# Gated cross-attention block: banks shared by narrow query tiles, and GpSimd rounds keys and spreads queries

## The chip, the cores and the metric

The kernel runs on one core of one Trainium2 chip. The metric is the device time of one execution in microseconds; it is quoted as the median of several runs. A profile is the record of one further execution, whose own time is given beside it.

## The reference

The inputs are x (8, 512, 256), a context of the same shape, and the weights of one attention layer and one mixture-of-experts layer; all arithmetic is float32. Cut to what is computed:

```python
x = x + tanh(g_xattn[0]) * attention(layernorm(x), ctx, ctx)     # 16 heads of 16 columns
x = x + tanh(g_ffn[0]) * ffn(layernorm(x))                       # 8 experts, 2 of them per token, and a shared one

# attention: q = x Wq^T + bq, k = ctx Wk^T + bk, v = ctx Wv^T + bv, each (8, 16, 512, 16)
QEr  = einsum('bhsd,ld->bhsl', q, Er)          # relative positions, Er (512, 16)
Srel = skew(QEr)                               # row r shifted left by 511 - r
attn = softmax(where(causal, (q k^T + Srel) / 4, -inf))
out  = attn v
# ffn: scores = softmax(x gate^T); top 2 of (scores + gate_b)
# per expert: h1 = x w1^T + b1; h3 = x w3^T + b3; y = swiglu(h1 * h3) w2^T + b2; sum weighted by scores
```

## The kernel before

The program has two parts, `attention` and `ffn`, one after the other; each gives every engine its own instruction list, and the lists meet at semaphores. The change lies in `attention` alone.

Work is cut into batches (8), stages and units. A stage is a group of HS = 4 heads (four stages a batch, 32 in all). A unit is one tile of 128 queries within a stage, numbered i = 0 to 3; as the mask is causal, unit i needs `WIDTH[i]` = 128 (i + 1) key columns. A unit has four steps, one per head h. The loop over batches is rolled; the 16 units in it are written out.

For one head of one unit the work goes through these stations. TensorE multiplies the queries by Er (`relative`, L636) into one of two banks pE; ScalarE copies that to E (`copy_e`, L364); SyncE stores E of all four heads to DRAM (`store`, L254) and loads it back skewed as R (`load`, L259); GpSimd masks the diagonal block of R (`mask`, L306). TensorE multiplies queries and keys (`products`, L642) into one of two banks pK; VectorE adds R, scales, and takes the row's extreme (`score`, L482) into S; ScalarE takes the exponential in place (`exponent`, L368). TensorE transposes S block by block (`turn`, L647) into one of two banks pT; VectorE copies that to PT (`copy_t`, L490). TensorE multiplies PT by the values (`sums`, L660) into pO; the values have a column of ones, so this yields the row sums too. VectorE copies pO (`copy_o`, L495), TensorE transposes it (`by_query`, L654, in a pT bank), VectorE inverts the row sums, divides, and adds to the residual X (`invert`, `divide`, `add`, L504 to L520).

These stations are staggered by hand. In unit n of the loop TensorE issues in step h:

```python
if h == 1: sums(b, n - 1)
pe.wait_ge(expd, u * HS + h + 1); turn(b, n, h)
if h == QUERY: by_query(b, n)          # QUERY = 2
products(cu, iu, h)                    # of unit n + 1
relative(ce, ie, h, 0)                 # of unit n + 5
```

and behind that, in some units, a piece of a projection into the bank pM for a later stage: keys in unit 1 (L629), queries in unit 2 (L627), values in unit 3 (`values`, L616), and in unit 0 of every second stage the transposes of the next batch's inputs. `turned` (L203) counts the transposes into pT in issue order, so that turn k waits until the bank of turn k - 2 has been copied; `ended` counts units.

Keys and queries are kept as a rounded high part and a low remainder, each in its own rows of one operand. For the keys ScalarE writes the rounded half twice (`evict` "k", L352, two instructions of 64 rows) and the unrounded keys xk once (L348); GpSimd subtracts (`split_k`, L287). For the queries ScalarE writes qhi and xq, VectorE makes qs (`split_q`, L474), and the 32 rows of each head are copied twice into a zeroed tile of their own: once by ScalarE (`place_q`, L358) and once by GpSimd (`place_q`, L296). TensorE waits for the split keys at the start of unit 3 (L718), and for the spread queries, two stages ahead, in the same place (L720).

## Time and profile before

| | |
|---|---|
| median of 3 runs | 1393.54 us (1393.46 to 1393.62) |
| the profiled execution | 1392.57 us |
| its span, first to last instruction | 1391.0 us |
| end of VectorE's work for attention | 772.6 us |
| first instruction of VectorE's part of the feed-forward | 779.4 us |

The span is counted from the first instruction of the profiled execution; the 1.6 us between span and time lie around it. An engine counts as busy while it executes, not while it waits for a semaphore or issues a transfer. TensorE's matmuls overlap one another, so that their durations add to more than the time they take; how long a piece takes is read from the start of one to the start of the next. Where a row ends in brackets, the engine stood idle that long before the instruction, and the name behind the arrow is what ended the wait.

### The profile page before, as it was taken

Reading aid. Unit: us, or ns where it says so; the run is one execution under the profiler, and the core shown is the slowest. Engines: PE = TensorE matmul, PEld = TensorE weight load, DVE = VectorE, ACT = ScalarE, POOL = GpSimd, SP = SyncE. Lnnn points to the kernel's source line nnn. Section 1 sums busy time; section 2 is a strip of 40 time slices with the busy share of each in tenths; the row PEclk is TensorE's granted clock in tenths of the full one; section 3 lists DMA queues with packets and bytes.
Section 4 is the critical chain, followed back from the end, with each engine's and each line's share of the span. In section 5 each row is a group of like instructions: output and inputs, shape, how many; then the busy total and the mean of one; then the engine's idle time right before and its main releaser. Section 6 shows DMA issues by size and latency. Waiting matters only on the chain. (4 is left out here: it accounts for less than half of the span.)

```text
span 1391.0 us, 33992 instructions
## 1 busy us (share of the span) xinstructions
PE 1245.6 (90%) x8515; PEld 864.8 (62%) x8516; DVE 1088.3 (78%) x3360; ACT 852.3 (61%) x1851; POOL 496.8 (36%) x610
## 2 busy tenths in 40 slices
PE   4599999999999999999999577998999999999995
PEld 2378777787777777777777344444555555555552
DVE  4488888888888888888888546687887777777774
ACT  1789888898888988889888434343223333333332
POOL 2223333333333333333333010578703344333333
PEclk9699999999999999999999899999999999999998
DMA  6558787877878778787787855335743333333332
GB/s 171 175 176 257 247 259 223 256 250 241 259 224 264 245 241 254 226 272 239 241 253 227 252 184 158 96 126 131 274 77 61 57 53 57 57 53 57 56 53 30
DMA packets 211326, 244.45 MB, mean 176 GB/s; under 512 B 25176, under 2 KB 171360, under 8 KB 211264
## 3 DMA queue, kind: packets, MB, share of 16 engines
q1 hardware_dynamic: 193280, 210.18, 49.5%
q0 software_dynamic: 17984, 33.67, 11.1%
q14 instruction: 51, 0.42, 0.1%
q8 instruction: 11, 0.18, 0.1%
HBM read 128.62 MB, written 115.18 MB: 175 GB/s over the span
## 5 line engine op out<-in xcount | busy, mean ns | idle before, releaser
L1456 PE MATMUL ph<-W,xT 128*128 (+1 forms) x824 | 390.3, 596 | 0.0
L371 ACT ACTIVATE S<-S,low 128x128 f32<-128x128 f32 (+3 forms) x515 | 288.4, 561 | 47.3 <-DVE low L486 36.1
L493 DVE COPY PT<-pT 128x384 f32<-128x384 f32 (+3 forms) x512 | 249.5, 487 | 37.2 <-PE pT L651 31.4
L651 PE MATMUL pT<-ident,S 128*128 128x128 f32 x1280 | 239.6, 285 | 17.0 <-DVE att L511 11.0
L486 DVE CUSTOM_DVE_ANT_0 S<-pK,R 128x128 f32<-128x128 f32 (+3 forms) x516 | 246.9, 479 | 3.8 <-PE pK L644 1.1
L366 ACT ACTIVATE E<-pE 128x128 f32<-128x128 f32 (+3 forms) x532 | 227.6, 430 | 31.8 <-PE pE L639 29.1
L311 POOL TENSOR_SCALAR_AFFINE_SELECT R<-R 128x512 f32<-128x512 f32 x130 | 82.8, 637 | 372.2 <-DMA R<-rel 371.5
L639 PE MATMUL pE<-er,qz 128*128 128x128 f32 (+3 forms) x532 | 178.9, 340 | 38.1 <-ACT E L366 30.9
L1456 PEld LDWEIGHTS ph<-W,xT 128*128 128x128 f32 x824 | 141.7, 192 | 100.2 <-issue 100.1
L644 PE MATMUL pK<-kz,qz 128*128 128x128 f32 (+3 forms) x516 | 202.9, 394 | 0.3 <-DVE low L486 0.3
L651 PEld LDWEIGHTS pT<-ident,S 128*128 128x128 f32 x1280 | 148.2, 144 | 76.2 <-DVE att L511 29.0
L1005 POOL DMA_INDIRECT out_dram<-y,add_idx x71 | 119.6, 1685 | 202.8 <-DMA out_dram<-y,add_idx 180.7
L1171 DVE TENSOR_TENSOR u<-ph,B 128x512 f32<-128x512 f32 x206 | 140.4, 688 | 65.3 <-PE ph L1456 58.6
L639 PEld LDWEIGHTS pE<-er,qz 128*128 128x128 f32 x532 | 103.4, 196 | 53.6 <-ACT E L366 42.3
L1065 ACT ACTIVATE aT<-pA 128x256 f32<-128x256 f32 x103 | 39.6, 384 | 154.5 <-PE pA L1488 154.5
L1057 ACT ACTIVATE xT<-pX 128x256 f32<-128x256 f32 x103 | 39.6, 384 | 140.1 <-PE pX L1452 140.1
L304 POOL CAST qz<-qs 32x512 fp32r<-32x512 f32 x130 | 79.1, 608 | 99.0 <-DVE qs L479 74.3
L1496 PEld LDWEIGHTS pY<-W2T,aT 128*128 128x128 f32 x412 | 75.7, 191 | 58.8 <-issue 37.9
L1496 PE MATMUL pY<-W2T,aT 128*128 (+1 forms) x412 | 106.9, 382 | 0.6 <-ACT aT L1065 0.6
L644 PEld LDWEIGHTS pK<-kz,qz 128*128 128x128 f32 x516 | 102.8, 199 | 0.5 <-DVE low L486 0.5
L294 POOL TENSOR_TENSOR kz<-xk,kz 64x512 fp32r<-64x512 f32 x66 | 84.3, 1278 | 43.4 <-ACT xk L348 37.1
L667 PE MATMUL pO<-PT,V 128*32 128x128 f32 x2592 | 98.4, 279 | 1.4 <-DVE PT L493 0.6
(165 smaller groups left out, 1965.7 us busy)
## 6 DMA issues: line engine op xcount, KB each, us to landing
rel<-E SPq DMA_DIRECT2D x33, 1024.0 KB, 4.9
R<-rel SPq DMA_DIRECT2D x33, 1024.0 KB, 6.2
rel<-E SPq DMA_DIRECT2D x33, 768.0 KB, 4.1
R<-rel SPq DMA_DIRECT2D x33, 768.0 KB, 6.8
rel<-E SPq DMA_DIRECT2D x33, 512.0 KB, 4.3
R<-rel SPq DMA_DIRECT2D x33, 512.0 KB, 5.1
scratch<-in_L_ffn_w_dram SPq DMA_DIRECT2D x40, 256.0 KB, 3.6
xrow<-slot_rows SPq DMA_DIRECT2D x71, 128.0 KB, 2.0
```

Source lines behind the costliest of these rows:

```text
L366: nc.scalar.activation(E[i][:, h, :], pE[h % 2][:, 0:WIDTH[i]], ACT.Copy).then_inc(e_out, 1)
L371: nc.scalar.activation(s, s, ACT.Exp, bias=low[i][:, h:h + 1], scale=-1.0).then_inc(expd, 1)
L486: nc.vector.tensor_tensor_reduce(out=S[i][:, h, :], in0=pK[h % 2][:, 0:WIDTH[i]], in1=R[i][:, h, :], scale=-SCALE, scalar=-MASKED, op0=ALU ...
L493: nc.vector.tensor_copy(PT[n % 2][:, h, 0:i + 1, :], place(n, h)[:, 0:i + 1, :]).then_inc(t_out, 1)
L639: nc.tensor.matmul(pE[h % 2][:, 0:w], qz[c % STAGES][h][:, P * i:P * i + P], er[:, SEQ - w:SEQ], start=True, stop=True).then_inc(e_mm, 1)
L644: nc.tensor.matmul(pK[h % 2][:, 0:w], qz[c % STAGES][h][:, P * i:P * i + P], kz[c % 2][h // 2][:, 0:w], start=True, stop=True).then_inc(k_ ...
L651: last = nc.tensor.transpose(place(n, h)[:, j, :], S[i][:, h, j * P:(j + 1) * P], ident[:])
L667: last = nc.tensor.matmul(pO[ROWS * h:ROWS * (h + 1), 0:P], V[c % 2][:, j, h, :], PT[n % 2][:, h, j, :], start=(j == 0), stop=(j == i))
L1005: nc.gpsimd.indirect_dma_start(out_rows, bass.IndirectOffsetOnAxis(add_idx[:, par:par + 1], axis=0), y[par][:], None, compute_op=ALU.add). ...
L1171: return nc.vector.tensor_tensor(out, a, b, op)
L1456: return nc.tensor.matmul(ph[k][:], xT[k][:, c, :], W13[:, e, c, at:at + F2], start=(c == 0), stop=(c == KD - 1))
L1496: last = nc.tensor.matmul(pY[:, 0:D], aT[:, c, :], W2[:, e_before, c, :], start=(c == 0), stop=(c == KD - 1))
```

## The change

- A bank of pE or pT is 512 columns wide. A unit of width 128 now puts its four heads into one bank, a unit of width 256 two heads (`SHARE = [4, 2, 1, 1]`). So a stage has 11 copies of E and 11 copies of PT instead of 16 each. In unit 0 all four heads are turned in step 1; in unit 1 two in step 0 and two in step 2.
- The sums of the four units of a stage stand side by side in pO; copy, transposes back, inversion, division and addition happen once a stage, in unit 0 of the next stage, four times as wide.
- The values are made for two stages at once, in unit 3 of stages 1 and 3.
- ScalarE no longer rounds the keys nor spreads the queries in the loop. GpSimd rounds the keys from xk ahead of each subtraction and makes both copies of the queries.
- In DRAM a row of `rel` holds the four heads side by side, so a store or load moves 128 rows of 4 x WIDTH elements instead of 512 rows of WIDTH. What runs over from the next head into a skewed row is masked.

The core of the diff:

```diff
-        V = [sb(f"V{i}", [P, TB, HS, VW]) for i in range(2)]
+        V = [sb(f"V{i}", [P, TB, 2 * HS, VW]) for i in range(2)]
-        rel = [[nc.dram_tensor(f"rel{c}_{i}", [HS, P, WIDTH[i]], F32) for i in range(TB)]
+        rel = [[nc.dram_tensor(f"rel{c}_{i}", [P, HS * WIDTH[i]], F32) for i in range(TB)]
         def tasks(c, i):
+            if i == 3 and c % 2 == 0:
+                return []
-        TURNS = HS + 1
+        COPIED = 4
+        SHARE = [4, 2, 1, 1]
+        FILLS = sum(HS // s for s in SHARE)
+        ahead_of = [sum(HS // s for s in SHARE[:i]) for i in range(TB)]
+        TURNS = (FILLS + 1) * STAGES
+        def heads(i, h):
+            return range(h, h + SHARE[i]) if h % SHARE[i] == 0 else range(0)
+        def turn_heads(i, h):
+            return (range(HS) if h == 1 else range(0)) if i == 0 else heads(i, h)
+        def filled(b, n, h):
+            return FILLS * (STAGES * b + n // TB) + ahead_of[n % TB] + h // SHARE[n % TB]
 # SyncE
-                sp.wait_ge(e_out, (UNITS * b + n) * HS + HS)
-                sp.dma_start(rel[c % 2][i][:].rearrange("h p w -> p h w"), E[i][:]).then_inc(e_dram[n % 2], 16)
+                sp.wait_ge(e_out, filled(b, n, HS - 1) + 1)
+                sp.dma_start(rel[c % 2][i][:], E[i][:].rearrange("p h w -> p (h w)")).then_inc(e_dram[n % 2], 16)
 # GpSimd, split_k and place_q
+                    nc.gpsimd.tensor_copy(k[hi, :], xk[hi, :]).then_inc(k_high, 1)
+                    pool.wait_ge(k_high, 2 * s + j + 1)
                     nc.gpsimd.tensor_tensor(k[lo, :], xk[hi, :], k[hi, :].bitcast(F32), ALU.subtract).then_inc(k_split, 1)
...
+                nc.gpsimd.tensor_copy(qz[c % STAGES][h][r, :], qs[r, :].bitcast(F32)).then_inc(q_split, 1)
+                pool.wait_ge(q_split, HS * s + h + 1)
                 nc.gpsimd.tensor_copy(qz[c % STAGES][h][o, :], qs[r, :].bitcast(F32)).then_inc(q_other, 1)
 # ScalarE
-                elif w == "k":
-                    for j, r in enumerate((UPPER, LOWER)):
-                        nc.scalar.activation(kz[c % 2][j][r, :], pM[r, :], ACT.Identity, bias=bk[r, c:c + 1]).then_inc(k_high, 1)
-                nc.scalar.activation(E[i][:, h, :], pE[h % 2][:, 0:WIDTH[i]], ACT.Copy).then_inc(e_out, 1)
+                nc.scalar.activation(E[i][:, hs[0]:hs[-1] + 1, :].rearrange("p h w -> p (h w)"),
+                                     bank(n, hs[0])[:, 0:len(hs) * WIDTH[i]], ACT.Copy).then_inc(e_out, 1)
-            for h in range(HS):
-                place_q(2, h, 2)
...
-                            evict("k", (c + 1) % STAGES, number(b, c, 1, "k"))
                             evict("xk", (c + 1) % STAGES, number(b, c, 1, "k"))
...
-                        if h >= 2 and i == 3:
-                            for head in (2 * h - 4, 2 * h - 3):
-                                place_q(c + 3, head, STAGES * b + c + 3)
 # VectorE
-                nc.vector.tensor_copy(oT[:], pO[:, 0:P]).then_inc(o_out, 1)
+                nc.vector.tensor_copy(oT[:], pO[:].rearrange("p (t q) -> p t q", t=TB)).then_inc(o_out, 1)
...
-                        if h == 1:
+                        if h == 1 and i == 0:
                             copy_o(b, n - 1)
-                        copy_t(b, n, h)
-                        if h == QUERY:
-                            invert(b, n)
-                        if h == QUERY + 1:
-                            add(b, n)
+                        if turn_heads(i, h):
+                            copy_t(b, n, turn_heads(i, h))
+                        if h == QUERY and i == 0:
+                            invert(b, c)
+                        if h == QUERY + 1 and i == 0:
+                            add(b, c)
...
-                        if h == 2 and i == 3:
+                        if h == 2 and i == 3 and c % 2:
                             evict("v", (c + 1) % STAGES, number(b, c, 3, "v"))
...
-                        if h == QUERY:
-                            divide(b, n)
+                        if h == QUERY and i == 0:
+                            divide(b, c)
...
+                    dve.wait_ge(av, ended(b, n - 1))
 # TensorE
-                n = HS * DH
+                n = 2 * HS * DH
...
-                        last = nc.tensor.matmul(pO[ROWS * h:ROWS * (h + 1), 0:P], V[c % 2][:, j, h, :], PT[n % 2][:, h, j, :],
+                        last = nc.tensor.matmul(pO[ROWS * h:ROWS * (h + 1), i * P:(i + 1) * P], V[c // 2][:, j, c % 2 * HS + h, :], PT[n % 2][:, h, j, :],
...
-                        pe.wait_ge(expd, u * HS + h + 1)
-                        turn(b, n, h)
-                        if h == QUERY:
-                            by_query(b, n)
+                        if turn_heads(i, h):
+                            pe.wait_ge(expd, u * HS + turn_heads(i, h)[-1] + 1)
+                            turn(b, n, turn_heads(i, h))
+                        if h == QUERY and i == 0:
+                            by_query(b, c)
...
-                        pe.wait_ge(e_out, (UNITS * b + ne) * HS + h - 1)
-                        relative(ce, ie, h, 0)
+                        if heads(ie, h):
+                            pe.wait_ge(e_out, filled(b, ne, h) - 1)
+                            relative(ne, heads(ie, h))
```

## Rows read from the trace of the kernel before

**Rows 1.** The page, busy us (share of the span) and instructions per engine.

```profile
PE 1245.6 (90%) x8515; PEld 864.8 (62%) x8516; DVE 1088.3 (78%) x3360; ACT 852.3 (61%) x1851; POOL 496.8 (36%) x610
```

**Rows 2.** Busy time by stretch, in the loop: start:end, length, per engine, clock, DMA.

```profile
380.00:480.00 100.00, 92.92 (x893) 76.55 (x892) 85.87 (x309) 88.12 (x188) 34.80 (x46) 1.00 0.78 245
```

**Rows 3.** Timeline of VectorE: start, us, engine, line, operation; first and last query split.

```profile
89.36 0.75 DVE L479 SCALAR_TENSOR_TENSOR qs<-qhi,low_rows,xq 128x512 fp32r<-128x512 f32 x1
...
766.87 0.75 DVE L479 SCALAR_TENSOR_TENSOR qs<-qhi,low_rows,xq 128x512 fp32r<-128x512 f32 x1
```

**Rows 4.** Waits from 200 to 800 us: who for whom, total us, times, longest.

```profile
PEld pT L651 <- DVE att L511: 23.5, 71, 0.8
PE pE L639 <- ACT E L366: 21.9, 26, 0.9
```

**Rows 5.** Timeline of TensorE over an odd and an even stage.

```profile
304.75 0.60 PE L651 MATMUL pT<-ident,S 128*128 128x128 f32 x4
...
306.92 1.05 PE L620 MATMUL pM<-wvT,ctxT 128*128 128x64 f32 x8
307.81 0.61 PE L651 MATMUL pT<-ident,S 128*128 128x128 f32 x4
...
315.20 0.44 PE L651 MATMUL pT<-ident,S 128*128 128x128 f32 x2 [0.57 <-DVE att L511]
...
320.25 0.55 PE L651 MATMUL pT<-ident,S 128*128 128x128 f32 x3
...
321.87 0.50 PE L639 MATMUL pE<-er,qz 128*128 128x512 f32 x1 [0.84 <-ACT E L366]
...
322.75 0.65 PE L667 MATMUL pO<-PT,V 128*32 128x128 f32 x16
323.32 0.55 PE L651 MATMUL pT<-ident,S 128*128 128x128 f32 x3
...
324.17 0.61 PE L612 MATMUL pM<-xnT,wqT 128*128 128x128 f32 x4
324.61 0.49 PE L651 MATMUL pT<-ident,S 128*128 128x128 f32 x3
...
327.21 0.60 PE L651 MATMUL pT<-ident,S 128*128 128x128 f32 x4
...
336.57 0.44 PE L651 MATMUL pT<-ident,S 128*128 128x128 f32 x2 [0.23 <-DVE att L511]
...
341.61 0.55 PE L651 MATMUL pT<-ident,S 128*128 128x128 f32 x3
```

**Rows 6.** Timeline of ScalarE in unit 2 of the odd stage.

```profile
318.83 1.39 ACT L354 ACTIVATE kz<-pM,bias_k 64x512 fp32r<-64x512 f32 x2 [0.37 <-PE pM L612]
```

**Rows 7.** Timeline of GpSimd in the same unit.

```profile
320.80 0.64 POOL L311 TENSOR_SCALAR_AFFINE_SELECT R<-R 128x512 f32<-128x512 f32 x1 [1.49 <-DMA R<-rel]
321.60 2.63 POOL L294 TENSOR_TENSOR kz<-xk,kz 64x512 fp32r<-64x512 f32 x2 [0.16 <-POOL R L311]
```

**Rows 8.** Groups by line and shape, 200 to 800 us: count, busy us, mean ns, idle.

```profile
L493 DVE COPY PT<-pT 128x512 f32<-128x512 f32 x106 | 73.0, 689 | 6.6 <-PE pT L651 6.6
L497 DVE COPY oT<-pO 128x128 f32<-128x128 f32 x105 | 30.5, 291 | 39.4 <-PE pO L667 36.9
L304 POOL CAST qz<-qs 32x512 fp32r<-32x512 f32 x106 | 64.5, 609 | 74.7 <-DVE qs L479 54.5 <-POOL qz L304 14.2 <-POOL R L311 5.9
```

**Rows 9.** Timelines of VectorE and GpSimd at one moment of unit 0.

```profile
336.83 0.72 DVE L519 SCALAR_TENSOR_TENSOR X<-att,tanh_g,X 128x64 f32 x1
336.86 0.61 POOL L304 CAST qz<-qs 32x512 fp32r<-32x512 f32 x1 [0.26 <-POOL qz L304]
```

**Rows 10.** Timelines: ScalarE before the loop, VectorE behind it.

```profile
64.78 2.57 ACT L362 ACTIVATE qz<-qs 32x512 fp32r<-32x512 f32 x4
...
772.34 0.28 DVE L519 SCALAR_TENSOR_TENSOR X<-att,tanh_g,X 128x64 f32<-128x64 f32 x1
...
779.44 10.55 DVE L1118 BATCH_NORM_STATS2 act_out<-X 128x6 f32<-128x256 f32 x32 [6.81 <-PEq L76]
```

More of the change, by code:

```diff
@@ L189, in parts, with bank, finished @@
                 blocks = {"k": ([0, 1], [2, 3], [], []), "v": ([], [0, 1], [2, 3], []), "q": ([0], [1], [2], [3])}
-                w = tasks(c, i)[0]
-                return [(w, blocks[w][h])] if blocks[w][h] else []
+                return [(w, blocks[w][h]) for w in tasks(c, i) if blocks[w][h]]
             return [(w, range(TB)) for w in tasks(c, i) if int(w[-1]) == h - 1]
         QUERY = 2
-        TURN = {h: h + (h > QUERY) for h in range(HS)}
-        TURN["o"] = QUERY + 1
-        TURNS = HS + 1
-        assert UNITS % 2 == 0
+        COPIED = 4
[3 more added lines that the diff above has]
+        TURNS = (FILLS + 1) * STAGES
+        assert TURNS % 2 == 0 and FILLS * STAGES % 2 == 0
+        def heads(i, h):
[4 more added lines that the diff above has]
+            return FILLS * (STAGES * b + n // TB) + ahead_of[n % TB] + h // SHARE[n % TB]
         def turned(b, n, h):
-            return TURNS * (UNITS * b + n + 1) + TURN[h]
+            before = (FILLS + 1) * (n // TB)
+            if h == "o":
+                return TURNS * b + before + 1
+            return TURNS * b + before + ahead_of[n % TB] + h // SHARE[n % TB] + (n % TB > 0)
         def place(n, h):
             return pT[turned(0, n, h) % 2]
+        def bank(n, h):
+            return pE[filled(0, n, h) % 2]
+        def finished(b, c):
+            return STAGES * b + c + 2
         def ended(b, n):
@@ L508, in divide @@
[L508 to L519 removed]
+                return place(n, turn).rearrange("p t (h d) -> p (t h) d", h=HS)
@@ new lines, in invert, with divide @@
+            def invert(b, c, turn="o"):
+                dve.wait_ge(t_mm, turned(b, TB * c, turn) + 1)
+                nc.vector.reciprocal(rsum[:], by_query(TB * c, turn)[:, :, DH]).then_inc(inv_done, 1)
+            def divide(b, c, turn="o"):
+                dve.wait_ge(inv_done, finished(b, c - 1))
+                dve.wait_ge(x_done, finished(b, c - 1))
+                nc.vector.tensor_tensor(att[:].rearrange("p t h d -> p (t h) d"), by_query(TB * c, turn)[:, :, 0:DH],
+                                        rsum[:].rearrange("p (n a) -> p n a", a=1).broadcast_to([P, TB * HS, DH]),
+                                        ALU.mult).then_inc(t_out, 1)
@@ L520, in add @@
+            def add(b, c, turn="o"):
+                dve.wait_ge(t_out, turned(b, TB * c, turn) + COPIED)
+                first, p = (TB * b if c else (TB * b + TILES - TB) % TILES), (c - 1) % STAGES
+                x = X[:, bass.ds(first, TB), HS * DH * p:HS * DH * (p + 1)]
+                nc.vector.scalar_tensor_tensor(x, att[:].rearrange("p t h d -> p t (h d)"), tanh_g[:, 0:1], x,
                                                ALU.mult, ALU.add).then_inc(x_done, 1)
@@ L596, in _ @@
             add(BATCH, 0, 0)
-            dve.wait_ge(x_done, ended(BATCH, 0))
+            dve.wait_ge(x_done, finished(BATCH, 0))
         @block.tensor
@@ L634, in task, with relative @@
                 return transposes([src[:, t4, k * P:(k + 1) * P] for t4 in range(TB)])
-            def relative(c, i, h, u):
+            def relative(n, hs):
+                c, i = n // TB, n % TB
                 w = WIDTH[i]
-                nc.tensor.matmul(pE[h % 2][:, 0:w], qz[c % STAGES][h][:, P * i:P * i + P], er[:, SEQ - w:SEQ],
-                                 start=True, stop=True).then_inc(e_mm, 1)
+                for k, h in enumerate(hs):
+                    last = nc.tensor.matmul(bank(n, h)[:, k * w:(k + 1) * w], qz[c % STAGES][h][:, P * i:P * i + P],
+                                            er[:, SEQ - w:SEQ], start=True, stop=True)
+                last.then_inc(e_mm, 1)
             def products(c, i, h):
@@ L710, in _ @@
                 products(0, 0, h)
-            pe.sem_inc(t_mm, TURNS)
+            pe.wait_ge(t_out, 3)
+            for i in range(TB - 1):
+                for h in range(HS):
+                    nc.tensor.matmul(pO[ROWS * h:ROWS * (h + 1), i * P:(i + 1) * P], V[1][:, 0, HS + h, :], PT[1][:, h, 0, :],
+                                     start=True, stop=True)
             with nc.Fori(0, BATCH, engines=[mybir.EngineType.PE], hint_back_edge=True) as b:
```

102 lines of the change are left out of this document (48 added, 54 removed).

## The prediction

> **What bounds the kernel now.** I read the page first: the program's span is 1391.0 us with TensorE busy for 90% of it, VectorE 78%, ScalarE 61%, GpSimd 36% [rows 1]. Then the busy time by stretch: inside the attention loop all three of the large engines are near full (TensorE 92.9, ScalarE 88.1, VectorE 85.9 of 100 us) while GpSimd has 34.8, at granted clock 1.00 [rows 2]. The change touches this loop alone, so next its period. One VectorE instruction, the split of the queries, runs once a stage; 32 of them lie between the first and last row shown, that is (766.87 - 89.36) / 31 = 21.86 us a stage [rows 3]; 32 stages make some 700 of the 1391 us. The waits say where TensorE stands still: 21.9 us in 26 stages for ScalarE's copy of E, and its weight loads 23.5 us for VectorE's division, which keeps a transpose bank [rows 4]. Last, TensorE's own order of work, unit by unit (a unit is one query tile; the row that begins each unit is its first transposes) [rows 5]. An odd stage: units 3 and 0 together 304.75 to 315.20 = 10.45, unit 1 5.05, unit 2 6.96. An even stage: 327.21 to 336.57 = 9.36, then 5.04 for unit 1. So TensorE's queue is the bound, with a hole in unit 2 and, in unit 0, a chain through VectorE.
>
> **The change, part by part, per stage.**
>
> *Unit 2.* Its first step takes 320.25 to 323.32 = 3.07; the next three take (327.21 - 323.32) / 3 = 1.30 each. The first also holds the 16 sums that the others lack, 323.32 - 322.75, which is under 0.6, so 1.9 would be due: 1.2 are lost. The row at 321.87 shows it: TensorE idle 0.84 until ScalarE has copied E [rows 5]. ScalarE is late because it has just rounded the keys, two instructions of 1.39 together [rows 6]. These two are removed, so the hole closes; the narrow copies of E that are merged and the four 32-row copies of the queries (2.57 for four in the row of the prologue [rows 10]) leave ScalarE too, which is then some 4 us a stage lighter. One transpose of sums leaves the unit as well, 0.1. Gain 1.3 (0.8, the idle time alone, to 1.4).
>
> *Unit 1.* Here TensorE waits for the division to free a bank; divisions in units 1 to 3 vanish, as one now serves the stage. The weight loads' wait of 23.5 / 26 = 0.9 a stage over all units [rows 4] bounds it. I take 0.35 (0 to 0.9), as only a third falls in this unit.
>
> *Units 3 and 0.* The values were made every stage, eight TensorE instructions of 64 columns in 307.81 - 306.92 = 0.89, twice. Four instructions of 128 columns take 324.61 - 324.17 = 0.44 [rows 5], 0.11 each, as at 64. So twice the columns cost the same, and values for two stages at once take 1.78 in the odd stage and nothing in the even one. VectorE then limits the even unit 3: four 512-wide copies at 0.69 [rows 8] and the split at 0.75 [rows 3] are 3.5 before its scores, against 5.0 - 1.78 for TensorE; I let 0.5 of the 1.78 return (0 to 1.3). Unit 0 now carries what four units shared: one 512-wide copy of the sums, 0.69 for 0.29 [rows 8], and one wide reciprocal, division and add. No row shows these at their new width; each lies between its present length and a 512-wide copy. Most of it stands beside TensorE's sums and projections; I charge 0.1 (0 to 1). Even stage: 1.78 - 0.5 - 0.1 = 1.2. Odd stage: the 0.1 against a transpose saved, so 0.
>
> The sum: odd 0 + 0.35 + 1.3 = 1.65, even 1.2 + 0.35 + 1.3 = 2.85, mean 2.25; times 32 = 72 us.
>
> *GpSimd.* It gains, a stage, four 32-row copies and two 64-row roundings. The first cost 0.609 [rows 8]; the second isn't in the trace: between that 0.61 and the key subtraction of 2.63 / 2 = 1.3 [rows 7]. I take 0.61, since it too has one input and 512 elements. GpSimd's 34.8 of 100 us are 7.6 a stage; with six more operations of 0.61 they are 11.3 in a stage of some 19.6, 58%, so it is no bound by sum; its lateness matters in one place. TensorE waits at the start of unit 3 for the split keys. In the trace GpSimd masks tile 0 at 320.80, splits until 321.60 + 2.63 = 324.23 [rows 7], and unit 3 begins at 327.21 [rows 5]: slack 2.98. The roundings with a hand-off of 0.2 each add 1.6 (to 3.0), and units 1 and 2 now end 1.65 earlier. That leaves -0.3 (to -1.7), but the mask waits for a load whose E copies are now finished after the third step of a unit, not its fourth, about 1 us sooner. I take 0.1 late, 3 us in all (0 to 1.7 a stage, 54 us). The spread of the queries has two further units before TensorE asks for it. The longer rows in DRAM move the same bytes; the transfers matter only through this mask, so they are priced with it.
>
> *The ends.* Before the loop ScalarE sheds the 2.57 of query copies that stand ahead of its first exponential [rows 10]: 3 us. Behind it VectorE is done at 772.62, yet the next part begins at 779.44 [rows 10]: the last load is issued after the last E copy, which moves from the end of unit 3 to its start. I take 4 of those 6.8 us. Together 7 (0 to 9).
>
> Total 72 - 3 + 7 = 76. The profiled execution took 1392.6, so 1316.6; the median of the runs stands 1.0 above it: 1318.
>
> A rule against the change: VectorE's add took 0.72 at 336.83, while a GpSimd cast ran from 336.86 to 337.47 [rows 9]; its usual length is 0.28 [rows 10]. The Trainium skill (SBUF — State Buffer, "Who interferes with whom") says that a VectorE instruction with two SBUF inputs and a GpSimd instruction that reads SBUF exclude each other for the whole instruction. By that rule, with which this row agrees, the add and the query split may each lose a cast; the price is rival B, worked out from rows.
>
> **The rivals.**
>
> A, the key split comes last: the roundings cost as much as the subtraction and the load of R doesn't land sooner, so TensorE stands at each unit 3. Price 1.7 x 32 = 54, less the 3 already in: 1369 in full, 1345 at half. For it: the slack is used up on paper. Against: GpSimd waits for that load now, so it can move.
>
> B, VectorE is held by GpSimd's extra reads: the add and the query split each wait out one cast of 0.61, 2 x 0.61 x 32 = 39: 1357. For it: [rows 9]. Against: only two instructions a stage have two SBUF inputs, and TensorE's projections follow both.
>
> C, slower: unit 0 becomes a serial chain. TensorE turns all four heads there at once, after the last exponential, VectorE copies a full bank of sums, TensorE turns four blocks back, VectorE inverts, divides, adds. If none of it is covered, unit 0 grows by 0.4 for the copy, 3 x 0.69 for the other three and 0.6 for the four-block transpose (the length in the row at 304.75) = 3.1. Against 2.25 saved elsewhere that is 0.85 x 32 = 27 lost, 20 with the ends: 1413. It decides from 2.25 + 7 / 32 = 2.5 us of growth. Against it: unit 0 has the smallest TensorE load, and VectorE scores the next tile meanwhile.
>
> D, more is freed than I count: nothing of the 1.78 returns (0.5 x 16 = 8) and the divisions' whole wait goes (0.55 x 32 = 18): 1292.
>
> **How the numbers follow.** Forecast 0.66, A 0.15, B 0.06, C 0.05, D 0.08. The forecast's own terms reach from 1300 to 1338. The range takes in D and A to a little past half: 1290 to 1350, leaving out C, B and the rest of A. A change under 0.2% (2.8 us) couldn't be told from none. Faster: all but C and a few in which A and B add up, 0.93; same 0.02; slower 0.05.
>
> **What would show it.** The split of the queries should recur after some 20.8 and 18.5 us in turn. The wait of TensorE for E should be gone, and the values stand in every other stage with the length of two of today's pieces. A is right if TensorE waits at unit 3 for GpSimd's key subtraction; B if the add or the split is often over 0.6; C if unit 0 exceeds 7 us with VectorE and TensorE waiting by turns. I am wrong if the period stays above 21 us, or if a line of the feed-forward part, which no edit touches, moves by more than a few us.

## The result, and the profile after

The changed kernel takes 1350.91 us (median of 4 runs, 1348.66 to 1354.77) against 1393.5 before: ratio 0.9701, 95% interval 0.9676 to 0.9726. It is 42.6 us faster, where 75 were forecast, and 0.9 us above the range. The profiled execution took 1348.66 us, its span is 1346.9. Some executions fall into a slower state with a lower granted clock; the ratios leave them out, and only the GpSimd part alone had any, two of ten.

The page of the changed kernel, busy time by engine, beside [rows 1]:

```profile
PE 1207.2 (90%) x8286; PEld 844.4 (63%) x8287; DVE 1029.5 (76%) x2800; ACT 714.2 (53%) x1485; POOL 615.6 (46%) x806
```

ScalarE has shed 138 us and GpSimd taken 119; VectorE lost 59. Busy time in the same 100 us of the loop as [rows 2], same columns:

```profile
380.00:480.00 100.00, 93.30 (x946) 79.22 (x944) 81.92 (x248) 73.45 (x148) 54.20 (x77) 1.00 0.74 258
```

ScalarE fell from 88 to 73, so it is no longer near full, yet VectorE only fell from 86 to 82 and TensorE stays at 93. The changed kernel's timeline of VectorE: first and last query split in the loop (they answer to [rows 3]) and the first instruction of the feed-forward part:

```profile
82.58 0.75 DVE L500 SCALAR_TENSOR_TENSOR qs<-qhi,low_rows,xq 128x512 fp32r<-128x512 f32 x1
...
720.03 0.75 DVE L500 SCALAR_TENSOR_TENSOR qs<-qhi,low_rows,xq 128x512 fp32r<-128x512 f32 x1
...
735.54 0.75 DVE L1157 BATCH_NORM_STATS2 act_out<-X 128x6 f32<-128x256 f32 x2 [3.40 <-PEq L76]
```

They divide the gain. The first split comes 6.8 us earlier. The 31 periods fell from 21.86 to (720.03 - 82.58) / 31 = 20.56, which is 40.1 us. From the last split to the feed-forward part it is 15.51 where it was 12.57 (766.87 to 779.44, [rows 3, 10]): 2.9 lost. The rest keeps its length within 0.2. The sum is the 44.1 by which the span shrank.

The changed kernel's waits from 200 to 740 us (engine, operand and line that waited, for whom, total us, times, longest), beside [rows 4]:

```profile
ACT S L396 <- DVE low L507: 130.2, 153, 2.2
DVE PT L514 <- PE pT L680: 63.6, 96, 1.0
PEld pK L672 <- DVE low L507: 28.9, 51, 1.1
PE pK L672 <- DVE low L507: 18.4, 39, 1.0
```

Both waits of [rows 4] are gone. In their place TensorE waits for VectorE's scores (`low`), ScalarE too, and VectorE waits for TensorE's transposes: the two engines wait by turns. The changed kernel's timeline of TensorE over two stages shows where; the first row of each unit answers to [rows 5]:

```profile
306.16 0.60 PE L680 MATMUL pT<-ident,S 128*128 128x128 f32 x4
...
308.54 1.11 PE L645 MATMUL pM<-wvT,ctxT 128*128 128x128 f32 x8
...
311.28 0.48 PE L672 MATMUL pK<-kz,qz 128*128 128x128 f32 x2
...
312.47 1.08 PE L699 MATMUL pO<-PT,V 128*32 128x128 f32 x32 [0.47 <-DVE PT L514]
...
315.92 0.65 PE L680 MATMUL pT<-ident,S 128*128 128x128 f32 x4 [0.23 <-ACT S L396]
...
320.53 0.49 PE L680 MATMUL pT<-ident,S 128*128 128x128 f32 x3
321.25 0.50 PE L672 MATMUL pK<-kz,qz 128*128 128x512 f32 x1 [0.23 <-DVE low L507]
...
322.93 0.55 PE L680 MATMUL pT<-ident,S 128*128 128x128 f32 x3
...
326.70 0.60 PE L680 MATMUL pT<-ident,S 128*128 128x128 f32 x4
...
330.39 0.31 PE L672 MATMUL pK<-kz,qz 128*128 128x128 f32 x1
331.65 0.39 PE L672 MATMUL pK<-kz,qz 128*128 128x256 f32 x1 [0.96 <-DVE low L507]
...
336.31 0.60 PE L680 MATMUL pT<-ident,S 128*128 128x128 f32 x4
...
341.01 0.49 PE L680 MATMUL pT<-ident,S 128*128 128x128 f32 x3
```

Units 3, 0, 1 and 2 of the stage with values begin at 306.16, 311.28, 315.92 and 320.53; those of the next, where unit 0 turns the inputs, at 326.70, 330.39, 336.31 and 341.01. Unit 0 has no transposes in its first step, so units 3 and 0 are cut, in both kernels, at the last product that TensorE issues in unit 3 (128x128; in the row of 311.28 it is merged with the first of unit 0). Two stages, in us, with the gain on their mean:

| unit | before | changed | gain forecast | gain measured |
|---|---|---|---|---|
| 3 | 5.03, 5.03 | 5.12 (values), 3.69 | 0.6, 3 and 0 together | 0.63 |
| 0 | 5.42 (inputs), 4.33 | 4.64, 5.92 (inputs) | | -0.40 |
| 1 | 5.05, 5.04 | 4.61, 4.70 | 0.35 | 0.39 |
| 2 | 6.96, 6.95 | 6.17, 6.22 | 1.3 | 0.76 |
| stage | | | 2.25 | 1.38 |

So unit 0 pays back most of what unit 3 gains, and unit 2 gives little over half. Each stage costs the same 20.5, since the short unit 3 stands before the long unit 0. Over all 31 periods the gains are 0.17 for units 3 and 0 together, 0.38 and 0.75: together 1.30.

Two places in the changed kernel's timeline of VectorE show what it does there. Ahead of unit 2 and, after the dots, in unit 3:

```profile
320.03 0.69 DVE L514 COPY PT<-pT 128x512 f32<-128x512 f32 x1 [0.75 <-PE pT L680]
320.64 0.55 DVE L507 CUSTOM_DVE_ANT_0 S<-pK,R 128x384 f32<-128x384 f32 x1
...
329.23 0.69 DVE L514 COPY PT<-pT 128x512 f32<-128x512 f32 x1 [0.94 <-PE pT L680]
...
330.04 0.75 DVE L500 SCALAR_TENSOR_TENSOR qs<-qhi,low_rows,xq 128x512 fp32r<-128x512 f32 x1
330.71 0.69 DVE L514 COPY PT<-pT 128x512 f32<-128x512 f32 x1
331.31 0.28 DVE L507 CUSTOM_DVE_ANT_0 S<-pK,R 128x128 f32<-128x128 f32 x1
```

VectorE stands 0.75 and 0.94 us for a transpose, then does the queued work one piece behind the other, and TensorE, which stood for nothing meanwhile, stands for a score: the product at 321.25 needs the bank that the score of 320.64 empties, and that of 331.65 the bank of the score at 331.31.

The key split of GpSimd in the changed kernel, beside [rows 7]:

```profile
321.15 0.63 POOL L343 TENSOR_SCALAR_AFFINE_SELECT R<-R 128x512 f32<-128x512 f32 x1 [2.10 <-DMA R<-rel]
322.04 0.60 POOL L321 CAST kz<-xk 64x512 fp32r<-64x512 f32 x1 [0.25 <-POOL R L343]
...
324.86 1.28 POOL L323 TENSOR_TENSOR kz<-xk,kz 64x512 fp32r<-64x512 f32 x1
```

The rounding costs 0.60, as taken, and the split ends at 326.14, 0.56 us before unit 3 (0.35 to 1.9 over all stages).

### The profile page after: what moved, and what is told of

It reads as the page before. It is cut to its first block and busy times, and to the rows that moved or that the text cites. A ratio compares the mean times of both kernels' runs of the same rounds, so it can differ in the third digit from the quotient of the medians.

```text
span 1346.9 us, 32212 instructions
## 1 busy us (share of the span) xinstructions
PE 1207.2 (90%) x8286; PEld 844.4 (63%) x8287; DVE 1029.5 (76%) x2800; ACT 714.2 (53%) x1485; POOL 615.6 (46%) x806
## 3 DMA queue, kind: packets, MB, share of 16 engines
q1 hardware_dynamic: 91136, 210.18, 46.9%
## 5 line engine op out<-in xcount | busy, mean ns | idle before, releaser
L514 DVE COPY PT<-pT 128x512 f32<-128x512 f32 (+1 forms) x352 | 224.9, 639 | 84.1 <-PE pT L680 79.6
L507 DVE CUSTOM_DVE_ANT_0 S<-pK,R 128x128 f32<-128x128 f32 (+3 forms) x516 | 242.3, 479 | 5.7 <-PE pK L672 3.6
L672 PE MATMUL pK<-kz,qz 128*128 128x128 f32 (+3 forms) x516 | 198.8, 391 | 23.7 <-DVE low L507 23.7
L680 PE MATMUL pT<-ident,S 128*128 128x128 f32 x1280 | 203.1, 278 | 7.2 <-ACT S L396 3.7
L1044 POOL DMA_INDIRECT out_dram<-y,add_idx x71 | 116.3, 1638 | 204.1 <-DMA out_dram<-y,add_idx 130.4
L390 ACT ACTIVATE E<-pE 128x512 f32<-128x512 f32 (+1 forms) x364 | 198.6, 547 | 7.5 <-PE pE L666 4.6
L666 PE MATMUL pE<-er,qz 128*128 128x128 f32 (+3 forms) x532 | 145.6, 326 | 8.6 <-ACT qz L403 4.7
L672 PEld LDWEIGHTS pK<-kz,qz 128*128 128x128 f32 x516 | 96.8, 190 | 42.1 <-DVE low L507 37.0
L666 PEld LDWEIGHTS pE<-er,qz 128*128 128x128 f32 x532 | 89.2, 193 | 14.4 <-ACT qz L403 9.5
L1020 POOL DMA_INDIRECT slot_rows<-ring,slot_idx x64 | 66.6, 1040 | 64.7 <-DVE slot_idx L1309 46.3
```

Source lines behind the costliest of these rows:

```text
L390: nc.scalar.activation(E[i][:, hs[0]:hs[-1] + 1, :].rearrange("p h w -> p (h w)"), bank(n, hs[0])[:, 0:len(hs) * WIDTH[i]], ACT.Copy).then ...
L507: nc.vector.tensor_tensor_reduce(out=S[i][:, h, :], in0=pK[h % 2][:, 0:WIDTH[i]], in1=R[i][:, h, :], scale=-SCALE, scalar=-MASKED, op0=ALU ...
L514: nc.vector.tensor_copy(PT[n % 2][:, h:h + len(hs), 0:i + 1, :], place(n, h)[:, 0:len(hs) * (i + 1), :].rearrange("p (h j) q -> p h j q", ...
L666: last = nc.tensor.matmul(bank(n, h)[:, k * w:(k + 1) * w], qz[c % STAGES][h][:, P * i:P * i + P], er[:, SEQ - w:SEQ], start=True, stop=True)
L672: nc.tensor.matmul(pK[h % 2][:, 0:w], qz[c % STAGES][h][:, P * i:P * i + P], kz[c % 2][h // 2][:, 0:w], start=True, stop=True).then_inc(k_ ...
L680: last = nc.tensor.transpose(place(n, h)[:, k * (i + 1) + j, :], S[i][:, h, j * P:(j + 1) * P], ident[:])
```

## The experiments

Theory 1, in most of the expectations: VectorE's pace and the order in its queue hold unit 0 and the start of unit 2. Rivals: GpSimd's added work, ScalarE, the merged values. Ratios are to runs of the kernel before on the same chip; the changed kernel's is 0.9701.

**The added GpSimd work left out.** This kernel leaves out the rounding of the keys and GpSimd's first copy of each query head.

```
-  nc.gpsimd.tensor_copy(k[hi, :], xk[hi, :])        # keys
-  nc.gpsimd.tensor_copy(qz[c % STAGES][h][r, :], qs[r, :].bitcast(F32))
+  pool.sem_inc(q_split, 1)
```

> The changed kernel with GpSimd's added copies left out: inside the loop and before it, the rounding of the keys and the first of the two query copies are not made, so their rows hold zeros; the semaphores are still raised. Theory 1, VectorE has become the pace: its queue (copy of the turned block, score, and in unit 0 the wide operations) and its standing idle behind TensorE's sums in step 1 cost the missing 0.9 us a stage; GpSimd has no part in it, so the time stays within 0.5% of the changed kernel, 1344 to 1357 us, and the period at 20.5. Theory 2, GpSimd's added reads hold VectorE up or its lateness holds TensorE up: most of the missing 30 us returns, 1315 to 1335 us, the period nearer 19.7.

Measured: 1350.0 us, 0.9703 (0.9681 to 0.9726), 20.56 a stage as in the changed kernel. GpSimd's added work costs nothing that shows in the changed kernel, which ends rivals A and B there.

**ScalarE evicts the turned inputs.** The two copies of unit 0 (0.69 each) go from VectorE's queue to ScalarE's.

```
 # vector:
-  if h in (1, 2) and i == 0 and c in (1, 3): evict(tasks(c, i)[h - 1], ...)
 # scalar, same step: the same line, as an activation with Copy
```

> The changed kernel with the two 512-wide copies of the turned inputs in unit 0 of every second stage moved from VectorE to ScalarE, which stands idle there. Theory 1: VectorE loses 2 x 0.61 us in 16 units, and the unit that holds them (5.92 long) comes down by 0.5 to 1.2: 1331 to 1343 us. Theory 2: those copies read PSUM and are not what GpSimd holds up: no change, 1347 to 1355.

Measured: 1339.66, 0.9611 (0.9589 to 0.9633), 11 us less. The unit 0 with inputs falls from 5.92 to 5.39, which is 8.5 us in 16 stages; the others stay within 0.06. The stretch behind the last split is 2.8 shorter. Theory 1 holds for this unit.

**Unit 0's turn ahead of the sums.** On TensorE and VectorE the turn, the copy and the product go before the sums of the step.

```
 # tensor (on vector, copy_o moves in the same way)
-  if h == 1: sums(b, n - 1)        # ahead of turn
+  if h == 1: sums(b, n - 1)        # behind products and relative
```

> The changed kernel with one thing reordered: in step 1 of each unit TensorE issues the transposes, products and E's matmuls first and the sums of the unit before behind them; VectorE takes its copy and score there before the copy of the sums. Theory 1: VectorE's idle time behind the sums (0.94 in unit 3, 0.33 to 0.5 in unit 0, 0.4 to 0.8 in unit 2) is mostly filled, and 0.5 to 1.5 us a stage come back: 1303 to 1335 us. Theory 2: order on TensorE doesn't matter, 1345 to 1355. It would be slower (above 1355) if the copy of the sums, now later, holds up the transposes back in unit 0.

Measured: 1373.49, 0.9858 (0.9839 to 0.9877), 23 us more than the changed kernel: both theories missed, and the case that the expectation names as the slower one came, though not by that wait alone. Its timeline of TensorE, at the turn of unit 0 and at the transposes back:

```profile
323.97 0.65 PE L680 MATMUL pT<-ident,S 128*128 128x128 f32 x4 [1.19 <-ACT S L396]
...
326.56 0.66 PE L688 MATMUL pT<-ident,oT 128*128 128x128 f32 x4 [0.81 <-DVE oT L520]
```

The sums had covered the wait for the last exponential; without them TensorE stands for it, 0.7 and 1.19 us by turns, and then for the copy of the sums, which now comes later. The order given was the better one.

**Shared banks alone.** ScalarE rounds the keys and copies the queries, as before the change; the rest is the changed kernel.

```
 # scalar gets back:  evict("k", ...) and place_q(c + 3, head, ...)
 # gpsimd loses:      tensor_copy to kz, first tensor_copy to qz
```

> The changed kernel without its GpSimd part: ScalarE rounds the keys and makes the first query copies as before, GpSimd only what it did before; shared banks, wide operations of unit 0 and values for two stages stay. By the prediction's own step the hole in unit 2 comes back with 1.3 us a stage and the first exponentials are 2.6 us later: 1380 to 1396. Theory 1: the hole is partly VectorE's now, so less comes back, 0.3 to 1.0 us a stage: 1360 to 1382. If GpSimd's added work costs more than ScalarE's relief brings: below 1350.

Measured: 1420.04, 1.0199 (1.018 to 1.0217): 28 us slower than before, which neither theory had. Its timeline of TensorE, in units 2 and 0:

```profile
348.89 0.50 PE L677 MATMUL pE<-er,qz 128*128 128x512 f32 x1 [0.88 <-ACT E L394]
...
361.79 0.65 PE L691 MATMUL pT<-ident,S 128*128 128x128 f32 x4 [1.05 <-ACT S L400]
```

The hole of unit 2 is back, and unit 0, which now turns all heads after the last exponential, stands for ScalarE as well. Unit 0 with inputs takes 7.0 us, unit 2 7.3 to 7.6.

**The GpSimd part alone,** in the kernel before, whose narrow tiles keep their own banks.

```
 # kernel before
+ pool:   tensor_copy(k[hi, :], xk[hi, :]); first tensor_copy to qz
- scalar: evict("k", ...) and place_q(c + 3, head, ...)
```

> The kernel before with only its GpSimd part: key rounding and the copies of the queries go from ScalarE to GpSimd, the banks of the narrow tiles stay as they were. Theory 1 (two bounds that hide one another: ScalarE's rounding and VectorE's single steps each hold the stage; freeing one shows the other): the wait of TensorE for ScalarE's exponentials goes from the list, units 3 and 0 lose some 0.5 us a stage, units 1 and 2 stay at 5.04 and 6.95, so 1393 - 32 x 0.5 = 1377, 1365 to 1388. Theory 2 (the parts add up without touching one another): the changed kernel gained 42.6 us and the shared banks alone lost 28 us, so the GpSimd part alone would be worth 69 us: 1324, 1315 to 1335.

Measured: 1398.24 over all ten executions, ratio 1.0026 (0.9999 to 1.0054): nothing gained. Both theories missed. In half the stages unit 2 falls from 6.95 to 5.85, as the hole is gone; in the other half it is 6.8 to 8.5. Its first step is short in all of them, as here from one turn to the next (timeline of TensorE):

```profile
336.76 0.55 PE L650 MATMUL pT<-ident,S 128*128 128x128 f32 x3
...
338.72 0.55 PE L650 MATMUL pT<-ident,S 128*128 128x128 f32 x3
```

That is 1.96, against 3.07 before and 2.40 in the changed kernel. So in the old order of VectorE's queue no other wait stood behind the hole; the wait of 321.25 comes with the shared banks. What makes unit 2 long is its end. Timelines of GpSimd and then of TensorE there:

```profile
339.20 0.63 POOL L317 TENSOR_SCALAR_AFFINE_SELECT R<-R 128x512 f32<-128x512 f32 x1 [3.08 <-DMA R<-rel]
```

```profile
344.52 0.65 PE L650 MATMUL pT<-ident,S 128*128 128x128 f32 x4 [1.76 <-POOL kz L297]
```

This is rival A, in a kernel that it was not written for. The mask comes 339.20 - 336.76 (where unit 2 begins) = 2.4 us into the unit, in the changed kernel 0.6 (321.15 - 320.53); so the keys are late by 1.76 and not early by 0.56. In the late half of the stages SyncE issues that load of R 1.2 us into unit 1, and the mask starts 6.3 us later (median); in the same stages of the changed kernel it is 0.9 and 3.9. So the load that makes GpSimd's work free is issued 0.3 us sooner, and some 2.4 us of the gain lie between issue and mask. The queue moved the same megabytes, in less than half the packets (the DMA queue of this kernel, then of the changed one):

```profile
q1 hardware_dynamic: 193280, 210.18, 48.9%
q1 hardware_dynamic: 91136, 210.18, 46.9%
```

That the longer rows in DRAM do this is likely but not shown, as no run changes them alone. The clock adds to the cost (this kernel's busy time behind the stand; the last three columns are granted clock, DMA share, GB/s):

```profile
344.50:350.00 5.50, 5.48 (x47) 5.03 (x48) 2.75 (x8) 1.64 (x5) 1.17 (x2) 0.60 0.92 295
```

Up to the end of this stand the granted clock is 1.00; behind it it is 0.60 in the mean of the stretch; from 346.5 to 355.0 it is 0.50, the lower of its two levels (1.2 of 2.4 GHz), and the unit that follows takes 8.66 us for 5.08. So it went in 6 of the 15 late stages, at 0.56 to 0.74 and 6.6 to 8.7 us; in the other nine the clock stayed at 1.00. An estimate from these units: 13 us of the time are the clock, so the GpSimd part alone would otherwise have gained some 10. With the single parts at +28 and +4 us and both together at -43, the gain still needs both.

**The second pair turned a step earlier** in unit 1, so that its copy doesn't stand for the key projection.

```
+  if i == 1: return {0: range(0, 2), 1: range(2, HS)}.get(h, range(0))
```

> The changed kernel with the second pair of heads of unit 1 turned one step earlier, so that VectorE's eviction of it no longer stands behind the key projection's turn on TensorE. Theory 1 (unit 2 opens late because VectorE comes out of unit 1 late with that pair: the score that unit 2's first key product waits for, 0.23 us, and the steps before it): unit 2 falls from 6.17 to some 5.7 us, time 1351 - 32 x 0.4 = 1338, 1330 to 1343. Theory 2 (VectorE's sum of work in units 1 and 2 decides, not its order): 1351, 1346 to 1356, unit 2 gives what unit 1 takes.

Measured: 1361.9, 0.9781 (0.9758 to 0.9804), 11 us more. A miss: unit 2 rose to 6.34 and unit 1, in half the stages, to 5.16. Its timeline of TensorE, at the second turn of unit 1 and in the first step of unit 2:

```profile
302.42 0.65 PE L682 MATMUL pT<-ident,S 128*128 128x128 f32 x4 [0.44 <-DVE PT L516]
...
326.62 0.50 PE L668 MATMUL pE<-er,qz 128*128 128x512 f32 x1 [0.17 <-ACT E L392]
```

The earlier turn stands for VectorE's copy of the block before it, which is the larger part of the loss. In unit 2 the first product starts 0.45 us behind the turn instead of 0.72, as theory 1 had it, but then the next one stands for ScalarE: a second wait right behind the one that was shortened.

**ScalarE copies the sums** (0.69 on VectorE).

```
-  vector: if h == 1 and i == 0: copy_o(b, n - 1)
+  scalar: nc.scalar.activation(oT[:], pO[:]..., ACT.Copy)
```

> The changed kernel with the wide copy of the sums (0.69 us on VectorE) on ScalarE. Theory 1 (VectorE's pace sets unit 0 of each stage): VectorE reaches the turned tiles 0.6 us earlier in unit 0, the unit without inputs falls from 4.64 to some 4.3, that with inputs from 5.92 to some 5.5: 1351 - 32 x 0.35 = 1340, 1333 to 1345. Theory 2 (in unit 0 the exponentials of ScalarE are late next, as when the turns were put ahead of the sums): the copy delays an exponential by its own time, TensorE stands for it, 1351 to 1372.

Measured: 1349.39, 0.9692 (0.9676 to 0.9708): the same. Unit 0 keeps 4.60 and 5.88. Theory 1 as "VectorE has too much work" falls: 0.69 us less of it there saves nothing, because VectorE waits there for TensorE in any case: its waits for transposes rose from 63.6 to 91.0 us. Theory 2 doesn't show either: TensorE's waits for exponentials stay as they were, and it stands 0.2 to 0.3 us for ScalarE's copy in half the stages. What counts is which piece stands ahead of a piece that TensorE needs.

**The values in every stage** at 64 columns, as before the change; nothing else is undone.

```
-  if i == 3 and c % 2 == 0: return []
-  bias = bv[:, HS * DH * c:HS * DH * (c + 2)]
+  bias = bv[:, HS * DH * c:HS * DH * (c + 1)]
```

> The changed kernel with the values made at 64 columns in every stage, as before the change, in place of 128 columns in every second one (one counted semaphore step on TensorE and VectorE stands in for the unit without values). Theory 1 (a products' run of some 0.95 us and its eviction lie on TensorE's turn in unit 3): every second stage gets 1.2 us back, 16 x 1.2 = 19 us: 1370, 1363 to 1376. Theory 2 (what unit 3 saves, unit 0 gives back, since VectorE is late there whatever unit 3 does): 1351 to 1358, with unit 0 behind each unit 3 shorter by what unit 3 is longer.

Measured: 1348.99, 0.9686 (0.967 to 0.9702): the same. Its timeline of TensorE (starts of unit 3, of the values, of units 0 and 1):

```profile
331.11 0.60 PE L681 MATMUL pT<-ident,S 128*128 128x128 f32 x4
...
333.50 1.05 PE L646 MATMUL pM<-wvT,ctxT 128*128 128x64 f32 x8
...
336.14 0.47 PE L673 MATMUL pK<-kz,qz 128*128 128x128 f32 x2
...
341.22 0.60 PE L681 MATMUL pT<-ident,S 128*128 128x128 f32 x4
```

The values of 64 columns cost 1.05 for eight instructions, those of 128 in the changed kernel 1.11: half of this work did vanish from TensorE. But unit 3 is 5.03 here against 3.69 there, and unit 0 is 5.08 against 5.92: of 1.34 us, 0.84 are given back at once; the other unit 0 gives back 0.17 more (4.47 against 4.64). A stage is 20.72 against 20.56, so the merge is worth some 5 us in the loop, and the stretch behind the last split, 5.2 us shorter for a reason told below, takes that away.

**The query split one step earlier,** into the 0.94 us in which VectorE stands.

```
+  if h == 1 and i == 3: split_q(...)      # ahead of copy_t
   if turn_heads(i, h): copy_t(b, n, turn_heads(i, h))
   ...
-  if h == 1 and i == 3: split_q(...)      # behind the score
```

> The changed kernel with VectorE's split of the queries (0.75 us) moved ahead of the copy of unit 3's second turn, where VectorE stands 0.94 to 0.99 us for TensorE. Theory 1 (unit 0 is long because VectorE enters it late, with work that could have stood in that hole): the unit 0 with inputs falls from 5.92 to some 5.2 us, that without from 4.64 to some 4.3, together 0.5 us a stage: 1351 - 32 x 0.5 = 1335, 1328 to 1341. Theory 2 (unit 0 is held by its own chain of sums, turn, copy, score and exponential, whenever VectorE enters it): 1351, 1347 to 1355.

Measured: 1342.98, 0.9635 (0.9606 to 0.9665), 8 us less. Its timeline of VectorE:

```profile
329.06 0.75 DVE L500 SCALAR_TENSOR_TENSOR qs<-qhi,low_rows,xq 128x512 fp32r<-128x512 f32 x1
```

and of TensorE, behind it in unit 0:

```profile
331.70 0.39 PE L672 MATMUL pK<-kz,qz 128*128 128x256 f32 x1 [0.30 <-DVE low L507]
```

TensorE's 0.96 is 0.30, and the unit 0 with inputs fell from 5.92 to 5.25, as theory 1 had it. The other kept its 4.64: half the expected gain. No instruction was taken away, only one put into a hole.

**The third score ahead of the copy** in unit 1 (in VectorE's queue, `score` before `copy_t` at step 2).

```
+  if turn_heads(i, h) and (i, h) != (1, 2): copy_t(...)
   score((i + 1) % TB, h, u + 1)
+  if (i, h) == (1, 2): copy_t(...)
```

> The changed kernel with VectorE's third score of unit 1 put ahead of the copy of the second turned pair, which stands 0.75 us for the key projection. Theory 1 (unit 2 opens late because that score frees its first product bank late): unit 2 falls from 6.17 to some 5.75 us and unit 1 keeps its 4.65: 1351 - 32 x 0.4 = 1338, 1332 to 1343. Theory 2 (what unit 2 gains another wait of TensorE takes back, as when the pair was turned earlier): 1351, 1347 to 1362.

Measured: 1347.47, 0.967 (0.965 to 0.969), not told from the changed kernel. By the trace unit 2 is 5.91 in half the stages and 6.20 in the others: a part of the step is due to this order.

**The three together,** and **with the eviction of the values behind the last score of unit 3.**

```
-  if h == 2 and i == 3 and c % 2: evict("v", ...)
+  if h == 3 and i == 3 and c % 2: evict("v", ...)
```

> The changed kernel with the turned inputs evicted by ScalarE (11 us by its own run), the split one step earlier and the third score ahead of the copy. Theory 1 (three places at which TensorE stands for VectorE, each its own): 1351 - 11 - 16 - 13 = 1311, 1303 to 1322. Theory 2 (one lateness of VectorE, from which each of the three takes the same): 1327 to 1340.

> As the three together, and the eviction of the values (0.69 us) one step later, behind the last score of unit 3, so that the copy that the sums wait for (0.47 us of TensorE in every second stage) comes earlier. Theory 1 (that wait ends with VectorE's queue): 16 x 0.4 = 6 us less than the three together. Theory 2 (the eviction then stands ahead of the copy of the sums and takes it back): within 2 us of the three together.

Measured: 1323.4, 0.95 (0.9468 to 0.9533), and 1318.05, 0.9468 (0.9446 to 0.949). The first lies between its two theories: the single gains, 11 + 8 + 3, make 22 and it gained 27, with unit 2 at 5.91 in both stages and unit 0 at 4.64 and 4.73. They add up, at smaller sizes than expected. The second is 5 us less, but its loop shows only 2 of them and the stretch behind its last split 1.5. The last kernel's splits of the queries:

```profile
82.65 0.75 DVE L503 SCALAR_TENSOR_TENSOR qs<-qhi,low_rows,xq 128x512 fp32r<-128x512 f32 x1 [0.27 <-ACT xq L383]
...
693.15 0.75 DVE L503 SCALAR_TENSOR_TENSOR qs<-qhi,low_rows,xq 128x512 fp32r<-128x512 f32 x1
```

(693.15 - 82.65) / 31 = 19.69 a stage, against 21.86 before: 2.17 gained where the forecast for the change alone was 2.25. So most of the missing gain was kept back by what stands ahead in VectorE's queue (three of the four moves change the order, one takes work away), and this version beats both kernels. That the two figures come so near is in part luck: units 3 and 0 gain 0.84 where 0.6 was forecast, unit 2 0.92 where it was 1.3.

**TensorE's program 24 and 96 steps longer** ahead of the loop, for the end of the span.

```
+  for _ in range(24):            # 96 in the second
+      pe.sem_inc(hold, 1)
   with nc.Fori(0, BATCH, engines=[mybir.EngineType.PE], ...) as b:
```

> The changed kernel with 24 semaphore steps more in TensorE's program ahead of the batch loop. Theory 1 (the 3.55 us that TensorE stands behind the loop go by where in its program the loop ends): that stretch changes to another size or goes, the loop itself stays at 20.53 us a stage; 1347 to 1352. Theory 2 (the stretch belongs to the sums behind the loop, whatever their place): it stays at 3.1 to 3.7 us, time 1351 plus at most 1.

> The changed kernel with 96 semaphore steps more in TensorE's program ahead of the batch loop. Theory 1: the stretch behind the loop differs from 3.55 us by over 1 us, or from that of the kernel with 24 steps more; 1346 to 1353. Theory 2: it stays at 3.1 to 3.7 us, time 1351 plus some 3 (96 steps at some 30 ns).

Measured: 1347.95, 0.9686 (0.967 to 0.9702), and 1359.13, 0.976 (0.9742 to 0.9777). Behind the end of its loop the changed kernel has a long stand of TensorE, amid the last sums, marked `issue` (it waits for nothing that the profile shows):

```profile
726.96 1.93 PE L699 MATMUL pO<-PT,V 128*32 128x128 f32 x30 [3.55 <-issue]
```

With 24 or 96 steps more it is gone, and the last split comes 10.46 us before the feed-forward part instead of 15.51. Theory 1 holds for the place. The other runs agree: the stand is there, 2.7 to 3.7 us long, in all ten versions above whose TensorE program differs from the changed kernel's in its order at most, and missing in the kernel before, in the GpSimd part alone and with the values in every stage, whose programs have another length. The Trainium skill ("Runtime: NRT & Kernel Launch", section "Instruction fetch mechanics") says that an engine's program is refilled in blocks of 256 instructions, mostly hidden, and that a taken branch to a place outside the two blocks held makes it wait; a stand that comes and goes with the program's length agrees with it, but 2.7 to 3.7 us are not hidden. No run shows the refill itself.

The two longer kernels have a stand in the first pass of the loop in its place, 2.67 us and

```profile
79.21 0.58 PE L672 MATMUL pK<-kz,qz 128*128 128x256 f32 x1 [13.66 <-issue]
```

This one is the added steps themselves, which lie in it (all instructions of their line, first with 24, then with 96; the last times are the first and last start):

```profile
L750 PEldq EVENT_SEMAPHORE  x24: 51/51/51, 63.9 to 67.5; - x24
L750 PEldq EVENT_SEMAPHORE  x96: 51/51/51, 64.1 to 78.7; - x96
```

They start some 0.15 us apart, (78.7 - 64.1) / 95, where the expectation took 0.03. For 72 steps that is 11 us, and the second kernel takes 11.2 us more than the first, which neither theory had.

## Why the prediction was wrong, point by point

Its sum was 72 for the loop, 3 off for GpSimd, 7 for the ends: 76. The profile has 32 x 1.30 = 41.6 for the loop, 0 for GpSimd, and 44.1 - 41.6 = 2.5 for the ends.

- *Unit 2, "so 1.9 would be due".* The hole did close: no wait of TensorE for E is left. With GpSimd's part alone the first step is 1.96, as due. In the changed kernel it takes 322.93 - 320.53 = 2.40, because the other half of the change alters unit 1: two heads are turned and copied at once, so that VectorE's third score starts 1.25 us behind their turn (319.39 to 320.64) and not 0.86 (318.63 to 319.49 before), while TensorE, with no turn left in the last step, comes sooner to the product that needs that score. The prediction worked out the closing of the hole with the queues as they were before. This term was 1.3 and measured 0.75, that is 0.55 x 32 = 18 us. It was below its own lower bound of 0.8. With the other orders the unit comes to 5.91, where 1.9 and three steps of 1.26 would be 5.68; some 0.2 of it remain unexplained.
- *Units 3 and 0.* "Twice the columns cost the same" was right, and values in every second stage took 1.34 from unit 3. The step that failed is "I let 0.5 of the 1.78 return": it looked for the return in unit 3 alone, and unit 0 behind it gives back 0.84 more, the other unit 0 0.17. The merge is worth some 0.3 in two stages where 1.28 was forecast. Together the term was 0.6 a stage and is 0.17: 14 us. VectorE's wide pieces stand ahead of the copy or score that TensorE waits for next. The 0.1 charged for the wide operations held: with the values in every stage units 3 and 0 take 9.83 at the mean of all stages, and 9.85 in the kernel before.
- *Unit 1* was right in size, 0.35 forecast and 0.38 measured, but only in part for its reason. The longest wait for the division, 0.57 at 315.20 [rows 5], stands ahead of the unit's first row and so in unit 0. Within the unit the kernel before waits longer for VectorE's copy of a turned block than for the division (its timeline of weight loads, at the last turn of unit 1 and the first of unit 2):

```profile
319.53 0.20 PEld L651 LDWEIGHTS pT<-ident,S 128*128 128x128 f32 x2 [0.37 <-DVE PT L493]
...
320.25 0.31 PEld L651 LDWEIGHTS pT<-ident,S 128*128 128x128 f32 x3 [0.25 <-DVE att L511]
```

  The shared banks take half of these turns away, which the term didn't count. The match is in part luck.
- *Periods of 20.8 and 18.5 in turn* were wrong: both are 20.5. I gave the even stage the short unit 3 and left out that the inputs' unit 0 stands right behind it and takes the time back.
- *GpSimd.* The rounding at 0.61 was right, the price of 3 us was not; the split ends early in all stages but one, where TensorE stands 0.3 us. The slack of 2.98 was read from one stage; over all stages of before it runs from 0.3 to 3.6. The load of R comes sooner, by 0.3 us for the reason given, the E copies, and by more between issue and mask, where the prediction put nothing down for the longer rows. That the work is free is so in part luck.
- *The ends.* 7 forecast, 2.5 measured. Ahead of the loop 3 were forecast and 5.5 came: the first split is 6.8 earlier, 1.3 of it units 1 and 2 of the first pass. TensorE's stand for the first exponential is gone; it was, in the timeline of the kernel before,

```profile
69.20 0.47 PE L651 MATMUL pT<-ident,S 128*128 128x128 f32 x1 [3.16 <-ACT S L371]
```

  Behind the loop 4 were forecast, and the gap ahead of the feed-forward part did fall from 6.81 to 3.40. But VectorE's work from the last split on takes 6.4 us longer, since TensorE stands 3.55 there, which was not in the sum; with 24 steps more, without the stand, it is 1.1 longer.
- *Rivals.* A and B didn't happen in the changed kernel; A did, at about its price of 1.7, in half the stages of the GpSimd part alone. On B: the Trainium skill ("SBUF — State Buffer", section "Who interferes with whom") says that a VectorE instruction with two SBUF inputs contends with a GpSimd instruction that reads SBUF. The wide add ran beside a GpSimd operation in all 32 stages and took 0.48 at the median, over 0.6 in 3 of them (longest 0.92); before, 4 of 29 adds beside one took over 0.6, so the row of [rows 9] was a rare case. The trace bears that rule out seldom here, and without GpSimd's added work the time is the same. C was wrong in size, as unit 0 grew by 0.40 and not by 2.5, but right in kind: TensorE and VectorE wait for one another there. Of its covers I had tested none; the last exponential and the copy of the sums, covered in the order given, cost 23 us when the sums are moved.
- The range was too narrow at its upper end. The terms' own lower bounds (0.8 in unit 2, 0 in unit 1, 1.3 returned and 1 charged) come to some 0.1 us a stage and a time near that of before, so 1338 doesn't follow from them; the range took the loop terms as nearly certain and put its width into A.

## What to carry to other kernels

When a wait goes, work out the next one with the queues as the change leaves them, not as the trace of before shows them. Read the queue of the engine that ends that next wait in order: what stands ahead of the piece that is needed, and is there a hole before it into which that piece's forerunner fits? Moving one 0.75 us instruction into a hole gained 8 us, while taking 0.69 us of work off the same engine in a place where it waits gained nothing. And undo both halves of a change one at a time: here each half, without the other, was no faster than the kernel before.

## What the runs showed of the hardware

- TensorE stood 2.7 to 3.7 us, marked `issue`, behind the end of a rolled loop in the changed kernel and ten more versions, and not in five whose TensorE program has another length.
- Semaphore steps in a row on TensorE's queue started 0.15 us apart (96 in 14.6 us).
- Eight products of 128 columns took 1.11 us, of 64 columns 1.05.
- A GpSimd cast of 64x512 took 0.60 us, the subtraction with two inputs 1.28.
- The same 210.18 MB went in 91136 packets instead of 193280, and from the issue of a 256 KB load to the mask behind it passed 3.9 us instead of 6.3 (medians of the same stages in two kernels that differ in more than that).
- Behind 15 stands of TensorE of 0.8 to 2.6 us the granted clock stayed at 1.00 in the next unit in nine and fell in six, to 0.56 to 0.74.
